# A relational graph layer on one core: the halving of the relation weights made to wait for the last one-hot tiles, and the run counts placed later in the message steps

## The chip, the cores and the metric

The kernel runs on one core of a Trainium2 chip. The metric is the device time of one execution in microseconds. A core has five engines with a queue of instructions each: PE (TensorE, matmuls), DVE (VectorE), ACT (ScalarE), POOL (GpSimd) and SP (SyncE, which here only issues transfers). They meet through semaphores. An instruction that waits holds up everything behind it in its own queue. Matrices are accumulated in PSUM; everything else lies in SBUF.

## The reference

`x` is 50000 rows of 256; there are 12500 edges, sorted by destination, each with one of 8 types.

```python
h = jnp.maximum(_layernorm(x, axis=-1), 0.0)
seg = dst * r + edge_type
sums = jax.ops.segment_sum(h[src], seg, num_segments=n * r)
cnt = jax.ops.segment_sum(jnp.ones_like(src, dtype=x.dtype), seg, num_segments=n * r)
mean = (sums / jnp.maximum(cnt, 1.0)[:, None]).reshape(n, r, fin)
out = jnp.einsum('nri,rio->no', mean, W) + h @ W_root + bias
x = x + relu(out)
```

## The kernel before

The nodes are worked through in 98 steps of 512 rows. Each step has two dense jobs (256 rows each: normalise, transpose, multiply by `W_root`, add to `x`), and some steps have edge jobs too. The steps fall into stages, in this order: 4 PRE steps; 10 SORT steps; 6 LINK steps; 18 MSG (message) steps; 4 BRIDGE steps; 25 AGG steps; the rest is ROOT. Counting is from 0, in steps of a stage and in jobs of a step.

In every job DVE takes the statistics of the rows (`bn_stats`, L656, two steps ahead of their use) and, from the square roots that ACT makes, `rstd` (L664) and `nmean` (L666). ACT normalises into `h` (L562), PE transposes `h` into `psT` (L1079), and ACT copies it to `hT_a` in the short 32-bit form (L570). DVE makes the rest, `hT_b` = `psT` - `hT_a` (L925). PE multiplies `hT_a` by the two halves of the weight and `hT_b` by the first half (L1122 for dense jobs, L1105 for messages). DVE adds the result to `xr` (L935). Some dense jobs are not split this way, and take eight matmul rows in the trace.

The edges are sorted by type in the SORT steps. There are 100 blocks of edges. For each one, GpSimd makes a one-hot matrix `lanes` (L466) and DVE a one-hot matrix `tiles1` (L747); DVE does both for the groups of five that `lanes_on_dve` names. PE multiplies the two (L1068), with every group of five blocks signalled by `s_tile`. In the third step from the end of SORT the eight roundings of the relation weights `w_a` by ACT (L599) are complete. GpSimd makes the second halves, `w_b` = `w_sb` - `w_a` (L471, eight pieces of 128x512), behind its last `lanes` in its queue. `w_sb` lies in the same memory as the gathered rows `gs`. So the first gather waits until all eight halvings are done (`s_halved`) and until DVE has stored the sorted indices `gidx` (L755, `s_gidx`).

In the 18 MSG steps there are five jobs each, in the order E D E D E (E for messages, D for dense). A message step works on six tiles of 128 gathered rows, which GpSimd fetches with one indirect transfer each (L477), into five slots: a slot comes free when its messages are stored (`m_out`). From message step 7 on, two blocks of destination rows (L483) are fetched as well in each step. The statistics of a gathered pair are taken two steps ahead, in jobs 1 and 2, and wait for the gather.

Small jobs on edge lists are laid between these: the table `msg_tasks`, keyed by message step and job, says behind which job DVE runs which one. They count how many edges of the same type and destination there are: scans forward and backward within a block (L808, L817, L821), a carry from block to block, a sum (L866), a product (L869), two reductions (L873) and the reciprocal (L884). PE turns the carries (L1054, `turn_carries`) and the weights (L1059, `turn_weights`) after job 2 of given message steps. DVE copies the turned weights (L888) for use in AGG, and makes a list for GpSimd's scatters (`need_i`).

In AGG, GpSimd fetches messages (L491) and destination rows (L483), PE sums them by a one-hot matrix (L1135), and in the end GpSimd scatters the result rows (L534).

Of the kernel before, what the change touches and what calls it, by code (L numbers as in the profile page):

```python
# [26 lines left out]
BATCH = 5  # L27
# [103 lines left out]
def build(nc, x, src, dst, etype, W, W_root, bias, out):  # L131
# [5 lines left out]
    BLOCK, BLOCKS, TILES, STEPS = pl.BLOCK, pl.BLOCKS, pl.TILES, pl.STEPS  # L137
# [9 lines left out]
    with ctx:  # L147
# [14 lines left out]
        def sem(name):  # L162
            return ctx.enter_context(nc.semaphore(name))
# [127 lines left out]
        s_tile = sem("s_tile")  # L291
# [67 lines left out]
        def part(c):  # L359
            wide = KC * R * F // WPARTS  # L360
            return slice(c * wide, (c + 1) * wide)
# [76 lines left out]
        def _(pool):  # L438
# [24 lines left out]
            for b in range(BLOCKS):  # L463
                if not lanes_on_dve(b // BATCH):
                    wait(pool, s_perm, b + 1 - RING)
                    G.tensor_scalar(lanes[:, b % RING, :], iota_f[:, :], coll[:, b:b + 1], None,  # L466
                                    ALU.is_equal).then_inc(s_lane, 1)

            for c in range(WPARTS):
                pool.wait_ge(s_rounded, c + 1)  # L470
                G.tensor_tensor(w_b[:, part(c)], w_sb[:, part(c)], w_a[:, part(c)].bitcast(F32),  # L471
                                ALU.subtract).then_inc(s_halved, 1)
# [24 lines left out]
            for s in range(MSG0, BRIDGE0):  # L497
                st = pl.step(s)
# [29 lines left out]
            for b in range(pl.FULL):  # L528
                if b % ATILES == 0:
                    edges_done(pool, pl.step(AGG0 + b // ATILES))  # L530
                steps_needed = G.value_load(need_i[0:1, 1, b:b + 1], min_val=1, max_val=STEPS)
# [98 lines left out]
        def _(dve):  # L630
# [265 lines left out]
            def steps_stored():  # L896
# [7 lines left out]
            msg_tasks = {(0, 4): take_destinations, (1, 4): destination_rows, (2, 4): destination_columns,  # L904
                         (3, 4): same_rows, (4, 3): forward_low, (4, 4): forward_high,
                         (5, 3): backward_high, (5, 4): backward_low, (6, 3): clear_carries, (6, 4): run_ends,
                         (7, 3): take_ends, (7, 4): join_blocks, (8, 1): carry_counts,
                         (8, 4): forward_joined, (9, 3): forward_high, (9, 4): take_carried,
                         (10, 3): backward_high, (10, 4): backward_low, (11, 3): both_ways, (11, 4): own_counts,
                         (12, 3): first_counts, (12, 4): last_counts, (13, 1): weights, (13, 4): take_weights,  # L910
                         (14, 3): steps_needed, (14, 4): steps_stored}

            def select(st):
                dve.wait_ge(d_in[st.nth % 2], 16 * (st.nth // 2 + 1))
# [105 lines left out]
        def _(pe):  # L1020
# [7 lines left out]
            def count_types():  # L1028
                from_dve()
                rowtot = total[0:BLOCKS, 0, :]  # L1030
                MM(psP[0:BLOCKS, 0:R], upper[0:BLOCKS, 0:BLOCKS], rowtot, start=True, stop=True)
                MM(psP[:, 16:16 + R], ones[0:BLOCKS, :], rowtot, start=True, stop=True).then_inc(s_pp, 1)

            def turn_rows(*rows_):
                from_dve()
                for i, row in enumerate(rows_):
                    ins = nc.tensor.transpose(psP[:, i * BLOCKS:(i + 1) * BLOCKS], row, ident[0:BLOCKS, 0:BLOCKS])
                ins.then_inc(s_pp, 1)

            def turn_types():  # L1040
                from_dve()
                nc.tensor.transpose(psP[0:1, 0:TILES], tile_col[0:TILES, :], ident[0:TILES, 0:TILES]).then_inc(s_pp, 1)

            def turn_ends():
                from_dve()
                for c in range(4):
                    ins = nc.tensor.transpose(psP[0:R, c * BLOCKS:(c + 1) * BLOCKS], link_col[:, c, :],
                                              ident[0:BLOCKS, 0:BLOCKS])
                ins.then_inc(s_pp, 1)

            def turn_carries():
                from_dve()
                for c in range(2):
                    ins = nc.tensor.transpose(psR[0:BLOCKS, c * R:(c + 1) * R], carry_row[:, 4 + c, :], ident[0:R, 0:R])  # L1054
                ins.then_inc(s_pp, 1)

            def turn_weights():
                from_dve()
                nc.tensor.transpose(psP[:, 0:BLOCKS], roww[:, :], ident[0:BLOCKS, 0:BLOCKS])  # L1059
                nc.tensor.transpose(psP[0:1, BLOCKS:2 * BLOCKS], rowd[:, P - 1:P],  # L1060
                                    ident[0:BLOCKS, 0:BLOCKS]).then_inc(s_pp, 1)

            def permute(b):
                if b % BATCH == 0:
                    pe.wait_ge(s_tile, b // BATCH + 1)
                if not lanes_on_dve(b // BATCH):
                    pe.wait_ge(s_lane, 1 + sum(1 for o in range(b) if not lanes_on_dve(o // BATCH)))
                MM(psR[:, 0:TILES], lanes[:, b % RING, :], tiles1[:, b % RING, :],  # L1068
                   start=(b == 0), stop=(b == BLOCKS - 1)).then_inc(s_perm, 1)

            def turn(j):
                pe.wait_ge(normed, j.n + 1)
                wait(pe, hT_ready, j.n - 1)
                old = pl.job(j.n - 2)
                if old and old.split:
                    pe.wait_ge(hb_ready, old.k + 1)
                for t in range(2):
                    for k in range(KC):
                        ins = nc.tensor.transpose(psT[j.n % 2][:, t * KC + k, :], h[j.n % 2][:, t, k * P:(k + 1) * P],  # L1079
                                                  ident[:, :])  # L1080
                ins.then_inc(turned, 1)

            def types_of(st):
                if st.s == MSG0:
                    pe.wait_ge(s_types, 1)
                    pe.wait_ge(s_halved, WPARTS)
                pack = nc.tensor.value_load(packs_i[0:1, st.nth:st.nth + 1], min_val=0, max_val=(1 << TYPE_BITS * MTILES) - 1)
                return [(pack >> (TYPE_BITS * e)) & (R - 1) for e in range(MTILES)]
# [40 lines left out]
            def join(j, c):  # L1129
                st, b = j.step, j.tile + c  # L1130
                if b % ATILES == 0:
                    pe.wait_ge(s_ready, st.nth + 1)
                    pe.wait_ge(m_in[st.slot], 16 * ATILES * (st.turn + 1))
                pe.wait_ge(carry, b + 1)
                MM(psO[j.n % PSLOTS][:, c, :], smat[st.nth % 2][:, b % ATILES, :], gs[:, st.gm + b % ATILES, :],  # L1135
                   start=False, stop=True, skip_group_check=True).then_inc(joins, 1)
# [6 lines left out]
            for st in pl.steps:  # L1143
                sort = range(st.nth * SORT_BLOCKS, (st.nth + 1) * SORT_BLOCKS) if st.kind == SORT else ()
                if st.kind == MSG:
                    types_now = types_of(st)
                for b in sort[:SORT_BLOCKS // 2]:
                    permute(b)
                for i, j in enumerate(st.jobs):
                    if pl.job(j.n + 1):  # L1150
                        turn(pl.job(j.n + 1))
                    product(j, types_now)
                    before = pl.job(j.n - 1)
                    if before and before.agg:
                        join(before, 1)
                    if i == 1 and st.s == 0:
                        count_types()
                    if i == 0 and st.s == PRE_STEPS - 1:
                        turn_rows(rowpf[:, 0, :], rowpf[:, 1, :], rows[:, :])
                    if i == 0 and st.s == LINK0 + 2:  # L1160
                        turn_types()
                    if i == 2 and st.kind == MSG:
                        if st.nth == 2:
                            turn_rows(rowg[:, :], rowp[:, :], rowo[:, :], rowd[:, 0:P])
                        if st.nth == 7:
                            turn_ends()
                        if st.nth == 8:
                            turn_carries()
                        if st.nth == 13:
                            turn_weights()  # L1170
                    if i == 0:
                        for b in sort[SORT_BLOCKS // 2:]:
                            permute(b)
# [21 lines left out]
```

## Time and profile before

| | us |
|---|---|
| time, median of 3 | 719.18 |
| lowest and highest | 716.22, 721.18 |
| the profiled execution | 721.9 |
| its span, first to last instruction | 720.1 |

| engine | busy us | share of the span | instructions |
|---|---|---|---|
| PE | 675.9 | 94% | 5241 |
| PE weight load | 647.6 | 90% | 5241 |
| DVE | 641.9 | 89% | 1377 |
| ACT | 600.2 | 83% | 1283 |
| POOL | 463.9 | 64% | 527 |

The profile is of one execution. Times inside it count from the start of its span. A row of a timeline gives start and duration of an instruction, or of several alike, and in brackets how long the engine was idle before it, and what ended that. Matmul durations overlap a little. PEclk is TensorE's granted clock as a share of full speed.

### The profile page before, as it was taken

To read this page: it belongs to the slowest core of one execution; us is meant where nothing else is said; L and a number is where in the kernel's file an instruction comes from. 1 tells how busy PE (TensorE), PEld (TensorE's weight loads), DVE (VectorE), ACT (ScalarE), POOL (GpSimd) and SP (SyncE) were. 2 spreads that over 40 slices of the span, in tenths; PEclk is the share of its full clock that TensorE was granted. 3 is DMA by queue.
4 is the path that set the end of the run, shared out by engine and by line. 5 is a ranking of instruction groups with operands and counts; after the bars stand their busy time and mean duration, and the time that the engine had idled before them with its cause. 6 is when DMAs were issued, how large, how long until landed. Compare 5 with 4: busy or idle time off the path is not lost.

```text
span 720.1 us, 16599 instructions
## 1 busy us (share of the span) xinstructions
PE 675.9 (94%) x5241; PEld 647.6 (90%) x5241; DVE 641.9 (89%) x1377; ACT 600.2 (83%) x1283; POOL 463.9 (64%) x527
## 2 busy tenths in 40 slices
PE   4899969999999997999999999999999999999990
PEld 3689959899999997998999999999999999999990
DVE  6999988988999996869999999999999889999980
ACT  4577748999999995999888888988888889999970
POOL 2099945756777777505777777777777777772221
PEclk9999989999999998999999999999999999999995
DMA  6754537987888876959787777777877779998741
GB/s 218 266 214 160 176 110 243 330 280 253 292 275 304 280 260 207 295 184 326 261 251 249 232 229 250 246 245 237 249 251 232 234 250 351 361 361 309 254 173 51
DMA packets 68617, 179.16 MB, mean 249 GB/s; under 512 B 10461, under 2 KB 27256, under 8 KB 68534
## 3 DMA queue, kind: packets, MB, share of 16 engines
q1 hardware_dynamic: 48582, 125.53, 50.2%
q0 software_dynamic: 19536, 51.79, 23.7%
q8 instruction: 46, 0.75, 0.4%
q10 hardware_dynamic: 416, 0.79, 0.3%
q14 instruction: 37, 0.30, 0.1%
HBM read 101.08 MB, written 78.56 MB: 249 GB/s over the span
## 4 chain that ended last, share of the span: by engine, by line
PE 65%; DVE 15%; POOL 9%; issue 4%; DMA 3%; ACT 2%; SPq 0%; POOLq 0%; ACTq 0%; DVEq 0%
PE psO L1122 38%; PE psT L1079 13%; POOL gs L477 7%; PE psO L1135 6%; PE psO L1105 5%; DVE tiles L747 5%; DVE raw L656 3%; DVE xr L935 3%; PE psO L1111 3%; POOL orow L483 2%; DVE hT_b L925 1%; DMA gs<-in_x_dram,gidx 1%; DMA xr<-in_x_dram 1%; DMA msgs<-gs 1%; ACT h L562 1%
## 5 line engine op out<-in xcount | busy, mean ns | idle before, releaser
L562 ACT ACTIVATE h<-xr,nmean,rstd 128x256 f32<-128x256 f32 x392 | 212.4, 591 | 31.1 <-DVE nmean L666 30.9
L925 DVE TENSOR_TENSOR hT_b<-psT,hT_a 128x512 fp32r<-128x512 f32 x274 | 187.3, 684 | 29.5 <-ACT hT_a L570 26.8
L1079 PE MATMUL psT<-ident,h 128*128 128x128 f32 x1200 | 182.4, 275 | 11.8 <-ACT h L562 11.8
L570 ACT ACTIVATE hT_a<-psT 128x512 fp32r<-128x512 f32 x274 | 161.3, 589 | 27.2 <-PE psT L1079 23.6
L1122 PE MATMUL psO<-wr_a,hT_a 128*128 128x256 f32 x880 | 171.0, 316 | 0.2 <-ACT hT_a L570 0.2
L1079 PEld LDWEIGHTS psT<-ident,h 128*128 128x128 f32 x1200 | 144.3, 142 | 24.2 <-issue 9.7
L1122 PE MATMUL psO<-wr_a,hT_b 128*128 128x256 f32 x880 | 142.8, 285 | 5.2 <-DVE hT_b L925 5.2
L534 POOL DMA_INDIRECT out_dram<-orow,oidx x99 | 97.7, 987 | 70.1 <-issue 34.9
L477 POOL DMA_INDIRECT gs<-in_x_dram,gidx x108 | 106.4, 985 | 54.3 <-issue 31.1
L1122 PE MATMUL psO<-wr_b,hT_a 128*128 128x256 f32 x880 | 141.1, 283 | 0.0
L935 DVE SCALAR_TENSOR_TENSOR xr<-psO,xr 128x512 f32<-128x512 f32 x196 | 133.8, 683 | 7.4 <-PE psO L1122 6.7
L1122 PEld LDWEIGHTS psO<-wr_a,hT_a 128*128 128x128 f32 x880 | 128.2, 190 | 5.4 <-ACT hT_a L570 0.7
L491 POOL DMA_INDIRECT gs<-msgs,midx x100 | 95.0, 950 | 58.0 <-issue 30.2
L656 DVE BATCH_NORM_STATS2 raw<-xr 128x6 f32<-128x512 f32 x196 | 128.7, 699 | 3.0 <-DMA xr<-in_x_dram 2.9
L1122 PEld LDWEIGHTS psO<-wr_a,hT_b 128*128 128x128 f32 x880 | 121.5, 192 | 6.6 <-DVE hT_b L925 6.4
L1122 PEld LDWEIGHTS psO<-wr_b,hT_a 128*128 128x128 f32 x880 | 120.1, 190 | 0.0
L483 POOL DMA_INDIRECT orow<-in_x_dram,gidx x100 | 98.2, 982 | 30.5 <-issue 29.9
L466 POOL TENSOR_SCALAR lanes<-iota_f,coll 128x128 f32<-128x128 f32 x90 | 53.1, 609 | 31.6 <-DVE coll L736 31.6
L590 ACT ACTIVATE psO<-bias_two 128x512 f32<-128x512 f32 x121 | 71.8, 593 | 0.0
L562 ACT ACTIVATE h<-orow,nmean,rstd 128x256 f32<-128x256 f32 x100 | 54.4, 592 | 16.3 <-DVE nmean L672 16.3
L1135 PE MATMUL psO<-gs,smat 128*128 128x256 f32 x200 | 59.4, 378 | 0.5 <-DVE gs L964 0.5
L562 ACT ACTIVATE h<-gs,nmean,rstd 128x256 f32<-128x256 f32 x108 | 58.8, 596 | 0.2
(177 smaller groups left out, 825.5 us busy)
## 6 DMA issues: line engine op xcount, KB each, us to landing
out_dram<-xr SPq DMA_DIRECT2D x98, 512.0 KB, 3.6
xr<-in_x_dram SPq DMA_DIRECT2D x97, 512.0 KB, 6.2
msgs<-gs SPq DMA_DIRECT2D x18, 768.0 KB, 5.3
smat<-dsts SPq DMA_DIRECT2D x25, 256.0 KB, 5.9
gs<-in_L_gnn_W_dram SPq DMA_DIRECT2D x2, 1024.0 KB, 13.0
gs<-in_x_dram,gidx POOLq DMA_INDIRECT x108
orow<-in_x_dram,gidx POOLq DMA_INDIRECT x100, 4.7
gs<-msgs,midx POOLq DMA_INDIRECT x100, 4.9
```

The costliest lines, as they stand in the source:

```text
L477: G.indirect_dma_start(out=gs[:, st.gx + k, :], out_offset=None, in_=x[:, :], in_offset=bass.IndirectOffsetOnAxis(ap=gidx[:, c:c + 1], axi ...
L483: G.indirect_dma_start(out=orow[:, place(b), :], out_offset=None, in_=x[:, :], in_offset=bass.IndirectOffsetOnAxis(ap=gidx[:, TILES + b:TI ...
L491: G.indirect_dma_start(out=gs[:, st.gm + k, :], out_offset=None, in_=msgs[:, :], in_offset=bass.IndirectOffsetOnAxis(ap=midx[:, c:c + 1], ...
L534: G.indirect_dma_start(out=out[:, :], out_offset=bass.IndirectOffsetOnAxis(ap=oidx[:, b:b + 1], axis=0), in_=orow[:, place(b), :], in_offs ...
L562: ins = A.activation(h[j.n % 2][:, c, :], rows1, ACT.Relu, scale=rstd[u][:, t:t + 1], bias=nmean[u][:, t:t + 1])
L570: A.activation(into[j.n % 2][:, :, :], psT[j.n % 2][:, :, :], ACT.Copy).then_inc(hT_ready, 1)
L656: ins = V.bn_stats(raw[st.s % 2][:, 2 * q:2 * q + 2, :].rearrange("p t c -> p (t c)"), rows2.rearrange("p t f -> p f t"))
L925: V.tensor_tensor(hT_b[j.n % 2][:, :, :], psT[j.n % 2][:, :, :], hT_a[j.n % 2][:, :, :].bitcast(F32), ALU.subtract).then_inc(hb_ready, 1)
L935: V.scalar_tensor_tensor(out=rows2, in0=psO[v][:, :, :], scalar=0.0, in1=rows2, op0=ALU.max, op1=ALU.add).then_inc(fin_d, 1)
L1079: ins = nc.tensor.transpose(psT[j.n % 2][:, t * KC + k, :], h[j.n % 2][:, t, k * P:(k + 1) * P], ident[:, :])
L1122: ins = MM(psO[v][:, t, :], left[u][:, t * KC + k, :], right[:, k, :], start=False, stop=(not j.agg and i == len(terms) - 1 and t == 1 and ...
L1135: MM(psO[j.n % PSLOTS][:, c, :], smat[st.nth % 2][:, b % ATILES, :], gs[:, st.gm + b % ATILES, :], start=False, stop=True, skip_group_chec ...
```

## The change

Two things are changed. First, GpSimd waits, between its last `lanes` and the first halving of the weights, until DVE has written the last group of one-hot tiles (`s_tile` at 20). Second, in `msg_tasks` the pieces of the run counts from `carry_counts` on are laid one job to two steps later, and PE turns the carries in message step 9 instead of 8, and the weights in 15 instead of 13.

```diff
                     G.tensor_scalar(lanes[:, b % RING, :], iota_f[:, :], coll[:, b:b + 1], None,
                                     ALU.is_equal).then_inc(s_lane, 1)
 
+
+            pool.wait_ge(s_tile, BLOCKS // BATCH)
             for c in range(WPARTS):
                 pool.wait_ge(s_rounded, c + 1)
                 G.tensor_tensor(w_b[:, part(c)], w_sb[:, part(c)], w_a[:, part(c)].bitcast(F32),
@@
-                         (7, 3): take_ends, (7, 4): join_blocks, (8, 1): carry_counts,
-                         (8, 4): forward_joined, (9, 3): forward_high, (9, 4): take_carried,
-                         (10, 3): backward_high, (10, 4): backward_low, (11, 3): both_ways, (11, 4): own_counts,
-                         (12, 3): first_counts, (12, 4): last_counts, (13, 1): weights, (13, 4): take_weights,
-                         (14, 3): steps_needed, (14, 4): steps_stored}
+                         (7, 3): take_ends, (7, 4): join_blocks, (8, 4): carry_counts,
+                         (9, 3): forward_joined, (9, 4): forward_high, (10, 3): take_carried,
+                         (10, 4): backward_high, (11, 3): backward_low, (11, 4): both_ways, (12, 4): own_counts,
+                         (13, 3): first_counts, (13, 4): last_counts, (14, 4): weights, (15, 4): take_weights,
+                         (16, 3): steps_needed, (16, 4): steps_stored}
@@
-                        if st.nth == 8:
+                        if st.nth == 9:
                             turn_carries()
-                        if st.nth == 13:
+                        if st.nth == 15:
                             turn_weights()
```

The changed kernel has two lines more, so each line number behind the first edit is higher by two. GpSimd's queue at the end of SORT, before:

```order
L466 TENSOR_SCALAR lanes<-iota_f,coll 128x128 [waits s_perm] x70
L471 TENSOR_TENSOR w_b<-gs,w_a 128x512 [waits s_rounded] x8
L477 DMA gs<-in_x_dram,gidx 128x256 [waits s_gidx,s_halved]
L477 DMA gs<-in_x_dram,gidx 128x256 x29
L477 DMA gs<-in_x_dram,gidx 128x256 [waits m_out0]
```

And now:

```order
L466 TENSOR_SCALAR lanes<-iota_f,coll 128x128 [waits s_perm] x70
L473 TENSOR_TENSOR w_b<-gs,w_a 128x512 [waits s_rounded,s_tile]
L473 TENSOR_TENSOR w_b<-gs,w_a 128x512 [waits s_rounded] x7
L479 DMA gs<-in_x_dram,gidx 128x256 [waits s_gidx,s_halved]
L479 DMA gs<-in_x_dram,gidx 128x256 x29
```

Only the wait on `s_tile` is new; the gathers still stand behind the halvings. The second place is message step 13 on DVE, jobs 1 and 2, where the statistics of the gathered rows of step 15 wait for their slot (`g_in0`). Before:

```order
L935 SCALAR_TENSOR_TENSOR xr<-psO,xr 128x512 [waits prods]
L656 BN_STATS raw<-gs 128x6 [waits g_in0]
L882 TENSOR_SCALAR roww<-roww 100x128
L883 MEMSET roww 100x1 [waits s_c]
L884 RECIPROCAL roww<-roww 100x128 [waits s_c]
L925 TENSOR_TENSOR hT_b<-psT,hT_a 128x512 [waits prods,hT_ready]
L656 BN_STATS raw<-gs 128x6 x2
```

And now, at the same jobs and those behind them:

```order
L937 SCALAR_TENSOR_TENSOR xr<-psO,xr 128x512 [waits prods]
L658 BN_STATS raw<-gs 128x6 [waits g_in0]
L927 TENSOR_TENSOR hT_b<-psT,hT_a 128x512 [waits prods,hT_ready]
L658 BN_STATS raw<-gs 128x6 x2
L927 TENSOR_TENSOR hT_b<-psT,hT_a 128x512 [waits prods,hT_ready]
L937 SCALAR_TENSOR_TENSOR xr<-psO,xr 128x512 [waits prods]
L875 TENSOR_REDUCE roww<-rank 100x64
```

The reciprocal has left this place, and the two reductions that stood a step earlier come behind job 3. The third place is PE after job 2 of message step 13, before:

```order
L1105 MATMUL psO<-w_a,hT_b 128x256 [waits hb_ready]
L1105 MATMUL psO<-w_a,hT_b 128x256 x3
L1059 MATMUL psP<-ident,roww 128x100 [waits s_pv]
L1060 MATMUL psP<-ident,rowd 1x100
L1079 MATMUL psT<-ident,h 128x128 [waits hb_ready,hT_ready,normed]
L1079 MATMUL psT<-ident,h 128x128 x3
```

Now the same rows, as L1107, L1061, L1062 and L1081, stand after job 2 of message step 15, and in step 13 the transposes follow directly on the message's last matmuls:

```order
L1107 MATMUL psO<-w_a,hT_b 128x256 [waits hb_ready]
L1107 MATMUL psO<-w_a,hT_b 128x256 x3
L1061 MATMUL psP<-ident,roww 128x100 [waits s_pv]
L1062 MATMUL psP<-ident,rowd 1x100
L1081 MATMUL psT<-ident,h 128x128 [waits hb_ready,hT_ready,normed]
L1081 MATMUL psT<-ident,h 128x128 x3
```

What moved is the wait on `s_pv`, the semaphore with which DVE says that the weights are there: by two message steps.

## Rows read from the trace of the kernel before

**Rows 1.** The page: granted clock in 40 slices of 18 us; chain by engine.

```profile
PEclk9999989999999998999999999999999999999995
...
PE 65%; DVE 15%; POOL 9%; issue 4%; DMA 3%; ACT 2%; SPq 0%; POOLq 0%; ACTq 0%; DVEq 0%
```

**Rows 2.** Timeline of DVE, end of SORT: start us, duration us, instruction, count.

```profile
84.82 1.46 DVE L747 TENSOR_SCALAR tiles<-iota_f,colq,cols_ 128x108 f32<-128x108 f32 x5
...
88.61 4.25 DVE L747 TENSOR_SCALAR tiles<-iota_f,colq,cols_ 128x108 f32<-128x108 f32 x5
...
92.98 1.05 DVE L666 SCALAR_TENSOR_TENSOR nmean<-raw,rstd 128x4 f32<-128x4 f32 x1
93.95 0.68 DVE L935 SCALAR_TENSOR_TENSOR xr<-psO,xr 128x512 f32<-128x512 f32 x1
94.55 4.69 DVE L747 TENSOR_SCALAR tiles<-iota_f,colq,cols_ 128x108 f32<-128x108 f32 x5
...
101.57 1.30 DVE L747 TENSOR_SCALAR tiles<-iota_f,colq,cols_ 128x108 f32<-128x108 f32 x5
...
102.99 0.16 DVE L666 SCALAR_TENSOR_TENSOR nmean<-raw,rstd 128x4 f32<-128x4 f32 x1
```

**Rows 3.** Timeline of GpSimd, end of SORT and first gather.

```profile
89.06 9.87 POOL L471 TENSOR_TENSOR w_b<-gs,w_a 128x512 fp32r<-128x512 f32 x8
112.95 1.18 POOL L477 DMA_INDIRECT gs<-in_x_dram,gidx  x1 [14.02 <-DVE gidx L755]
```

**Rows 4.** Timeline of PE, end of SORT.

```profile
90.26 1.89 PE L1122 MATMUL psO<-wr_sb,hT 128*128 128x256 f32 x8
...
101.10 1.22 PE L1122 MATMUL psO<-wr_a,hT_b 128*128 128x256 f32 x4 [4.20 <-DVE hT_b L925]
102.12 2.30 PE L1068 MATMUL psR<-tiles,lanes 128*128 128x108 f32 x10
...
105.06 3.07 PE L1122 MATMUL psO<-wr_sb,hT 128*128 128x256 f32 x8
```

**Rows 5.** Windows: stretch, length, busy us of each engine, granted clock, DMA share, GB/s.

```profile
100.00:105.00 5.00, 3.90 (x18) 3.90 (x19) 4.93 (x13) 2.37 (x5) 0.00 (x0) 0.56 0.09 36
...
271.00:281.00 10.00, 6.22 (x32) 5.82 (x31) 5.47 (x10) 3.22 (x7) 7.56 (x9) 0.68 0.57 188
```

**Rows 6.** Timeline of PE, job 0 of message steps 13, 14, 15; the turn; step 15's job 3.

```profile
265.94 0.95 PE L1105 MATMUL psO<-w_a,hT_a 128*128 x4
...
275.54 0.43 PE L1059 MATMUL psP<-ident,roww 100*128 100x100 f32 x1 [3.78 <-DVE roww L884]
...
282.81 0.72 PE L1105 MATMUL psO<-w_a,hT_a 128*128 x4
...
292.52 0.72 PE L1105 MATMUL psO<-w_a,hT_a 128*128 x4
...
299.56 0.64 PE L1122 MATMUL psO<-wr_a,hT_b 128*128 128x256 f32 x4
```

**Rows 7.** Timeline of DVE: statistics of gathered rows, end of LINK and message step 13.

```profile
134.34 1.90 DVE L656 BATCH_NORM_STATS2 raw<-gs 128x6 f32<-128x512 f32 x3
...
273.54 0.70 DVE L656 BATCH_NORM_STATS2 raw<-gs 128x6 f32<-128x512 f32 x1 [2.04 <-DMA gs<-in_x_dram,gidx]
```

**Rows 8.** Timeline of GpSimd: gathers of the message steps, first fetch of messages.

```profile
126.99 0.95 POOL L477 DMA_INDIRECT gs<-in_x_dram,gidx  x1 [0.31 <-issue]
...
183.56 0.94 POOL L477 DMA_INDIRECT gs<-in_x_dram,gidx  x1 [1.13 <-DMA msgs<-gs]
...
257.47 1.55 POOL L483 DMA_INDIRECT orow<-in_x_dram,gidx  x1 [0.30 <-issue]
...
286.88 0.95 POOL L477 DMA_INDIRECT gs<-in_x_dram,gidx  x1 [0.31 <-issue]
...
328.15 0.95 POOL L491 DMA_INDIRECT gs<-msgs,midx  x1 [27.79 <-DMA msgs<-gs]
```

**Rows 9.** The chain that ended last, step 15's last gather: start us, length us.

```profile
266.84 6.67 DMA gs<-in_x_dram,gidx
```

## Prediction

> **What bounds the kernel now.** I read four views, in this order. The page's slices and its chain first: TensorE's granted clock is full everywhere but in a few slices, one of them the sixth (90 to 108 us), and the chain runs 65% of the span over PE and 15% over DVE [rows 1]. So time is lost where PE stands still, and the question is where that is. The timelines of the engines around the sixth slice answer it first. There DVE is the engine that sets the pace: it has no idle time between its rows. Five one-hot tiles (L747) take it 1.46 us while GpSimd writes its lanes, but the next two fives take 4.25 and 4.69 us, and a tiny `nmean` (L666) takes 1.05 us instead of 0.16. The last five, at 101.57, take 1.30 us [rows 2]. GpSimd's timeline shows what lies beside them: the eight halvings of the relation weights (L471) run from 89.06 to 98.93, one behind the other, and after that GpSimd stands idle 14.02 us until the gather indices exist [rows 3]. PE pays for it: it stands 4.20 us until a `hT_b` comes, and then works near the lower of its two clock levels (1.2 and 2.4 GHz; the granted mean is 0.56 of full from 100 to 105 us), so that a group of eight takes 3.07 us where it took 1.89 before the stand, and one of ten 2.30 [rows 4, 5].
>
> The second place is message step 13. The weight turn (L1059) stands in PE's queue behind job 2 of that step, and PE waits 3.78 us for it; the granted mean from 271 to 281 us is 0.68 [rows 5, 6]. From job 0 of step 13 (265.94) to job 0 of step 14 (282.81) are 16.87 us; the next step takes 9.71 [rows 6]. The reciprocal that PE waits for (L884) is itself queued on DVE behind the statistics of the gathered rows of step 15, which stood 2.04 us for their gather [rows 7].
>
> **The change part by part.**
>
> *A. The halvings wait for the last one-hot tiles.* No instruction is added or removed, only the wait. Beside an idle GpSimd the tile fives cost 1.30 us. So DVE gains (4.25 - 1.30) + (4.69 - 1.30) + (1.05 - 0.16) = 7.2 us, all of it on the path, since DVE is gapless there [rows 2]. The 4.20 us stand of PE is part of these 7.2, not more. Without the stand the clock should hold: the x10 and x8 groups alone are then 1.0 (2.30 against an estimated 1.3, which is 2.30 times 0.56) and 1.2 us (3.07 - 1.89) shorter [rows 4]; I take 2.2 us. Bounds: 0, if ACT or DVE set the pace there at once, and 3.2 with the transposes between them counted too.
>
> The halvings now start when the last tile is written, about 102.8 - 7.2 = 95.6, and take the same 9.87 us, to 105.5; that is 6.6 to 7.4 us ahead of the gather start of 112.95, and I take the gathers at 106.3, so 6.65 us earlier [rows 3]. Under them now lie other DVE instructions: `bn_stats`, `hT_b`, `xr` and two `nmean`. Of these, only `nmean` was seen to suffer beside a halving (1.05 us); `xr` at 93.95 kept its usual 0.68 [rows 2]. Two `nmean` at +0.89 are 1.8 us, of which the second has PE work in front of it; I take a loss of 1.0, bounds 0 and 1.8. For `bn_stats` beside a halving there is no row: bounds are nothing and the +0.6 us each of a tile (3.39 / 5); I take nothing, as it is nearest to the undisturbed `xr`, which like it has one of its inputs at most in SBUF and 512 elements to a partition.
>
> The Trainium skill, "SBUF — State Buffer", section "Who interferes with whom", says that DVE and GpSimd share a port pair as an exclusive lock, which a DVE instruction with two SBUF inputs asks for and one with a single SBUF input outside the 2-port modes doesn't. By it both `nmean` would be held for up to a whole halving (2 x 1.1 = 2.2 us lost, time 708.2), and `bn_stats` not at all; the trace agrees in that one `nmean` was held 0.89 us.
>
> The gathers then gain less than PE does (6.65 against 7.2 + 2.2 - 1.0 = 8.4). The tightest need is that of the second gather: its last transfer was issued at 126.99 and DVE read the rows at 134.34 without a wait, 7.35 us later [rows 7, 8]. That room shrinks by 1.75 to 5.6 us. A landing was 6.67 us in the chain (the piece at 266.84) [rows 9]. So DVE waits about 1.1 us there; I take 1.0 off. **A = 7.2 + 2.2 - 1.0 - 1.0 = 7.4 us.** From here on GpSimd follows PE again: it waited 1.13 us for a stored message block at 183.56, the last such wait that counts [rows 8].
>
> *B. The run counts come later.* DVE's scans and sums keep their durations. They move by one job to two steps; the weights are now made at the end of step 14 and turned in step 15, one step's worth of work after they exist. So PE's 3.78 us wait goes, and the 0.50 us one for the carries as well. But the 2.04 us for the gather stay: they were ahead of the weights in DVE's queue, and the next `hT_b` stands behind them too. PE alone could win 16.87 - 9.71 = 7.16 us. What limits it is GpSimd, which from 183.56 on waits for nobody (1.25 us a gather, 8 a step, 10.0 us, against PE's 9.71). The last gather of step 17 is issued at 286.88 [rows 8]; with 6.67 us [rows 9] it lands at 293.55. Behind it are one `bn_stats` (0.70 us) [rows 7] and one `hT_b` (about as long): 294.9. PE's matmul that needs this `hT_b` ran at 299.56 [rows 6]. So 4.7 us are to be had there. The scans that collide with GpSimd's gathers (1.55 instead of 0.95 at 257.47 [rows 8]) stay six in number; the sixth, `own_counts`, moves from ahead of the last gathers of step 15 to about their end, worth 0 to 0.6. I take 0.1. **B = 4.8 us**, bounds 2.0 (PE still stands 3 us and drops its clock once) and 7.2.
>
> Nothing is laid past the queues of SP. The later consumers of the weights are far off: GpSimd needs them after the message gathers, which began at 328.15 after 27.79 us idle for the last message store [rows 8], and that release moves with PE. The remaining stages are PE's own work or start from it, so I let the whole gain through.
>
> Sum: 7.4 + 4.8 = 12.2 us. Against the profiled execution: 720.1 span (721.9 with what lies around it) to 707.9 (709.7). Its own time lies 2.7 above the median of 719.18; the median goes to 719.2 - 12.2 = **707.0 us**.
>
> **Rivals.**
> 1. *The halvings slow other work (0.12).* Six `bn_stats` reads at +0.6 and the two `nmean` in full: 3.6 + 0.8 off A; 711.4. For it: `bn_stats` reads and writes SBUF as the tiles do, and those suffered. Against it: the undisturbed 0.68 of `xr` beside the halvings [rows 2].
> 2. *The gather wait takes the place of the weight turn (0.10).* If PE stands about 3 us at step 13 or 14 for `hT_b` the clock falls again, as it did after 4.20 and 3.78: B = 2.0, 709.8. For it: 2.04 us are there already. Against it: PE has two thirds of a product that needs no `hT_b`, about 1.4 us, ahead.
> 3. *All of B (0.08).* Gathers land in 5 us rather than 6.67: B = 7.2, 704.6, and down to 702 if the clock's 3.2 us come too.
> 4. *No effect (0.04).* The end is set by GpSimd's scatters or by the DMA queues and not by these waits: 719. Against it: the idle 27.79 us at 328.15, which says that GpSimd follows PE.
> 5. *Slower (0.02).* The halvings get interleaved with DVE's work and stretch, so the first gathers come late. At twice the 1.23 us each (9.87 / 8) they end at 115.3, the gathers start 3 us later than before, of which 0.7 is room (7.35 - 6.67); DVE stands some 10 us near 124, and PE drops its clock (3 us more): A = -2.3 - 3 = -5.3, and with B the time is 719.7. So it decides from about 2.5 us each; at 3.1 us each the gathers start 5 us later still, and the time is 724.7. Against it: beside ten tiles the eight took no more than 9.87 us [rows 3].
>
> **How the numbers follow.** The forecast has 0.64. Its own spread is from the clock's 0 to 3.2, the collisions' 0 to 1.8, the early gather's 0 to 2 and B's 4 to 6: 703 to 711. With rivals 1 to 3 the range is 702 to 713. A measurement of this kernel can tell about 1% (7.2 us) from no change: faster means under 712.0. That takes in 0.62 of the forecast, all of rival 3, and most of 1 and 2: 0.87. Within 1%: 0.11. Slower: 0.02.
>
> **What would show it.** After the change: every L747 five near 1.3 us from 88.6 on, the halvings from about 95.6 with unchanged length, no PE stand over 1 us before 100 us, full clock in the sixth slice; the first gather near 106; L1061 (the weight turn) without a wait; the DVE wait for the gathers of step 15 still there, at 2 us or some more, and perhaps one of about 1 us near the first message steps. Wrong would be: `bn_stats` longer than 0.7 us beside halvings (rival 1), a clock under 0.9 in the windows of steps 13 and 14 (rival 2), or a gather start later than 108.

## The result, and the profile after

| | us |
|---|---|
| changed kernel, median of 8 | 712.83 |
| kernel before, median of 8 on the same chip | 719.94 |
| ratio, 95% interval | 0.9905, 0.9884 to 0.9925 |
| profiled execution of the changed kernel, and its span | 712.93, 711.1 |

The kernel became 7.1 us faster by the medians, 0.95% by the ratio (0.75 to 1.16%). The forecast was 12.2 us. Between the two profiled executions the difference of the spans is 9.0 us: that of the kernel before took 721.9 us, 2.0 above its median of 719.94, and that of the changed kernel 0.1 above its own.

The page of the changed kernel, to be read beside [rows 1]: the digit of the sixth slice has gone from 8 to 9, and so has that of the sixteenth. The chain now runs over GpSimd for 14% of the span, where it was 9%.

```profile
PEclk9999999999999999999999999999999999999996
...
PE 59%; POOL 14%; DVE 13%; issue 5%; DMA 4%; ACT 3%; SPq 0%; POOLq 0%; DVEq 0%; ACTq 0%
```

The timeline of DVE, changed kernel (start us, duration us), answers to [rows 2] and [rows 7]:

```profile
88.70 1.31 DVE L749 TENSOR_SCALAR tiles<-iota_f,colq,cols_ 128x108 f32<-128x108 f32 x5
...
90.81 1.31 DVE L749 TENSOR_SCALAR tiles<-iota_f,colq,cols_ 128x108 f32<-128x108 f32 x5
...
95.88 1.25 DVE L668 SCALAR_TENSOR_TENSOR nmean<-raw,rstd 128x4 f32<-128x4 f32 x1
...
97.65 1.29 DVE L658 BATCH_NORM_STATS2 raw<-xr 128x6 f32<-128x512 f32 x2
...
104.95 0.90 DVE L668 SCALAR_TENSOR_TENSOR nmean<-raw,rstd 128x4 f32<-128x4 f32 x1
...
127.08 1.91 DVE L658 BATCH_NORM_STATS2 raw<-gs 128x6 f32<-128x512 f32 x3 [1.55 <-DMA gs<-in_x_dram,gidx]
...
288.01 0.70 DVE L658 BATCH_NORM_STATS2 raw<-gs 128x6 f32<-128x512 f32 x1 [3.98 <-DMA gs<-in_x_dram,gidx]
```

The tiles take 1.31 us a five, two `nmean` run into the halvings (1.25 and 0.90 us), and `bn_stats` doesn't suffer (1.29 us for two). The sorted indices came at 102.15, 9.6 us earlier than before. The wait for gathers in step 13 is gone. In its place DVE stands 3.98 us at message step 15, for the gathers of step 17.

GpSimd's timeline, changed kernel, beside [rows 3] and [rows 8]:

```profile
95.84 9.99 POOL L473 TENSOR_TENSOR w_b<-gs,w_a 128x512 fp32r<-128x512 f32 x8 [6.67 <-DVE tiles L749]
106.12 1.18 POOL L479 DMA_INDIRECT gs<-in_x_dram,gidx  x1 [0.29 <-POOL w_b L473]
...
177.19 0.94 POOL L479 DMA_INDIRECT gs<-in_x_dram,gidx  x1 [0.56 <-DMA msgs<-gs]
...
251.10 1.61 POOL L485 DMA_INDIRECT orow<-in_x_dram,gidx  x1 [0.30 <-issue]
```

PE's timeline, changed kernel, beside [rows 4] and [rows 6]: jobs 0 and 2 of message step 0, job 0 of step 15, the weight turn, and the stand behind it.

```profile
130.06 1.00 PE L1107 MATMUL psO<-w_a,hT_a 128*128 x4 [1.78 <-ACT hT_a L572]
...
135.83 0.72 PE L1107 MATMUL psO<-w_a,hT_a 128*128 x4
...
279.25 0.72 PE L1107 MATMUL psO<-w_a,hT_a 128*128 x4
...
284.68 0.25 PE L1061 MATMUL psP<-ident,roww 100*128 100x100 f32 x1
...
289.35 1.22 PE L1124 MATMUL psO<-wr_a,hT_b 128*128 128x256 f32 x4 [2.73 <-DVE hT_b L927]
...
291.08 1.20 PE L1107 MATMUL psO<-w_a,hT_a 128*128 x4
```

Three windows (length, busy us by engine, granted clock, DMA share, GB/s), beside [rows 5]. The clock is at its upper level from 90 to 108 us. It is at 0.50, the lower of its two levels (1.2 of 2.4 GHz), in two places: from 132 to 135 us, about 2 us behind the end of the 1.78 us stand, and after the 2.73 us stand. The slices of the page hide both, as each of the two slices still has a mean of 0.90.

```profile
90.00:108.00 18.00, 18.00 (x143) 17.39 (x142) 17.45 (x40) 14.95 (x32) 11.56 (x10) 1.00 0.50 176
...
132.00:135.00 3.00, 3.00 (x15) 2.85 (x15) 1.91 (x4) 2.32 (x5) 2.22 (x3) 0.50 0.94 315
...
289.00:292.00 3.00, 2.65 (x12) 2.65 (x13) 2.71 (x5) 0.54 (x2) 2.09 (x4) 0.50 0.87 330
```

The ledger of the profiled pair reads: job 0 of message step 0 came 7.25 us earlier (137.31 before, 130.06 now), but job 2 of that step only 5.7 us (141.49 before, 135.83 now), as PE went over these jobs at the lower clock. Job 0 of step 15 came 13.3 us earlier (292.52 in [rows 6], 279.25 now), and the first summing matmul of AGG 8.7 us (it was at 341.44). So 7.6 us were won within the message steps, about as much as the gap of 16.87 - 9.71 in [rows 6] and the 0.50 us wait for the carries together, and 4.6 of them were given back from step 15 on.

```profile
332.74 0.67 PE L1137 MATMUL psO<-gs,smat 128*128 128x256 f32 x2 [0.54 <-DVE gs L966]
```

What gave them back is shown by the chain, changed kernel: the last gather of step 17, start and length.

```profile
279.36 8.62 DMA gs<-in_x_dram,gidx
```

### The profile page after: what moved, and what is told of

Read it like the earlier page. It is cut to its first block, busy times and chain, and to the rows that moved or that the text cites. A ratio compares the mean times of both kernels' runs of the same rounds, so it can differ in the third digit from the quotient of the medians.

```text
span 711.1 us, 16600 instructions
## 1 busy us (share of the span) xinstructions
PE 672.6 (95%) x5241; PEld 645.1 (91%) x5241; DVE 634.8 (89%) x1377; ACT 599.8 (84%) x1283; POOL 462.1 (65%) x527
## 4 chain that ended last, share of the span: by engine, by line
PE 59%; POOL 14%; DVE 13%; issue 5%; DMA 4%; ACT 3%; SPq 0%; POOLq 0%; DVEq 0%; ACTq 0%
PE psO L1124 35%; PE psT L1081 12%; POOL gs L479 10%; PE psO L1137 6%; DVE tiles L749 4%; PE psO L1107 3%; PE psO L1113 3%; DVE raw L658 3%; DVE xr L937 3%; POOL orow L485 3%; DMA gs<-in_x_dram,gidx 2%; POOL w_b L473 1%; ACT h L564 1%; DVE hT_b L927 1%; DMA xr<-in_x_dram 1%
## 5 line engine op out<-in xcount | busy, mean ns | idle before, releaser
L1081 PE MATMUL psT<-ident,h 128*128 128x128 f32 x1200 | 182.0, 275 | 10.8 <-ACT h L564 10.8
L1081 PEld LDWEIGHTS psT<-ident,h 128*128 128x128 f32 x1200 | 143.9, 142 | 23.1 <-issue 9.7
L485 POOL DMA_INDIRECT orow<-in_x_dram,gidx x100 | 96.3, 963 | 30.5 <-issue 30.2
```

Of the source, the lines that this page charges most:

```text
L485: G.indirect_dma_start(out=orow[:, place(b), :], out_offset=None, in_=x[:, :], in_offset=bass.IndirectOffsetOnAxis(ap=gidx[:, TILES + b:TI ...
```

## The experiments

Each ratio is to the kernel before, run on the same chip.

Theory 1: GpSimd's row of transfers in the message steps sets when they may end. With two destination blocks a step it has 8 transfers (10.0 us) against PE's 9.7, so a PE that comes earlier only meets the last gathers. The rival, theory 2: the parts of the change add, and the later counts lose something of their own.

### Each part alone

*halving_only*, the kernel before with the first part of the change:

```diff
+            pool.wait_ge(s_tile, BLOCKS // BATCH)
             for c in range(WPARTS):
```

> The wait of the halvings on the last one-hot tiles, without the later counts. Theory 1 (GpSimd's row of gathers sets when the message steps may end, so the two parts of the change share one limit): job 0 of message step 0 comes 7.2 us earlier, as in the changed kernel; step 13 shows the wait for the weight turn again, 3 to 4 us, with the clock at its lower level behind it; the time is 6 to 7.5 us under the kernel before. Theory 2 (the parts add, and the later counts lose something of their own): 7.2 us or more, 0 to 2 us better than the whole change.

Measured: 713.52 us, ratio 0.9918 (0.9901 to 0.9935), 5.9 us faster by the ratio. Job 0 of message step 0 is at 129.75. In DVE's and PE's timelines the turn's wait is back, in nearly the size of [rows 6], and the last gather is late by 0.94 us too:

```profile
265.93 0.70 DVE L657 BATCH_NORM_STATS2 raw<-gs 128x6 f32<-128x512 f32 x1 [2.01 <-DMA gs<-in_x_dram,gidx]
...
289.42 0.71 DVE L657 BATCH_NORM_STATS2 raw<-gs 128x6 f32<-128x512 f32 x1 [0.94 <-DMA gs<-in_x_dram,gidx]
```

```profile
267.93 0.30 PE L1060 MATMUL psP<-ident,roww 100*128 100x100 f32 x1 [3.74 <-DVE roww L885]
```

The clock stayed up in the first message steps here (job 2 of step 0 follows job 0 by 4.20 us; in the changed kernel by 5.77). The halvings' wait alone is most of the whole change (0.9918 against 0.9905), just under the 6 to 7.5 us of theory 1 and well under theory 2's 7.2.

*counts_only*, the changed kernel without it:

```diff
-            pool.wait_ge(s_tile, BLOCKS // BATCH)
             for c in range(WPARTS):
```

> The later counts, without the wait of the halvings. Theory 1: the weight turn waits for nothing, job 0 of step 15 comes some 6 us earlier, but then DVE stands 2 to 4 us for the gathers of step 17 and PE about 2 to 3 us behind it; 1 to 3 us under the kernel before. The sum of my prediction says 4.8 us under it. Theory 2: no gain or slower, with the loss in the stretch of the moved scans and not at a gather.

Measured: 718.7 us, ratio 0.9981 (0.9967 to 0.9996), 1.4 us faster. The turn waits for nothing, and DVE and PE stand at step 15 instead, more than I had expected, for a gather that takes longer still to land (first fence: the chain, start and length):

```profile
283.71 9.41 DMA gs<-in_x_dram,gidx
```

```profile
293.15 0.70 DVE L656 BATCH_NORM_STATS2 raw<-gs 128x6 f32<-128x512 f32 x1 [4.73 <-DMA gs<-in_x_dram,gidx]
```

```profile
294.49 0.74 PE L1122 MATMUL psO<-wr_a,hT_b 128*128 128x256 f32 x4 [3.48 <-DVE hT_b L925]
```

So the loss is at a gather, as theory 1 has it, and not in the stretch of the moved scans. The forecast's 4.8 us (a ratio of 0.9933) lies outside the interval.

### GpSimd's row made shorter

The 22 destination blocks that lay between the message gathers are issued behind them; GpSimd has idle time there (27.79 us in [rows 8]).

```diff
-AHEAD0, AHEAD = 7, 2
+AHEAD0, AHEAD = 7, 0
```

*both_late_blocks*, on the changed kernel:

> The whole change, and GpSimd issues the 22 destination blocks that were laid between the message gathers of steps 7 to 17 behind the last of these gathers (two blocks a step become none; the same 30 transfers are issued before the first fetch of messages). Theory 1: a step's gathers then take 7.5 us of GpSimd's time against 9.7 of PE, DVE's wait of 3.98 us and PE's of 2.73 us at step 15 go, the clock stays up; 4 to 5.5 us under the changed kernel, 11 to 13 under the one before. Theory 2: within 1 us of the changed kernel.

Measured: 706.24 us, ratio 0.9816 (0.9801 to 0.9831), 13.2 us faster than before and 6.4 us faster than the changed kernel by the ratios, somewhat more than the 4 to 5.5 expected. In the waits from 176 to 280 us GpSimd now waits for PE's messages nine times, where the changed kernel has one such wait of 0.6 us; and the page's chain is PE's:

```profile
POOL gs L479 <- DMA msgs<-gs: 20.1, 9, 3.8
```

```profile
PE 77%; DVE 13%; POOL 3%; DMA 2%; issue 2%; ACT 2%; SPq 0%; POOLq 0%; ACTq 0%; DVEq 0%
```

DVE waits for no gather in the message steps. This settles for theory 1. It has the lowest ratio of all, though the interval of the kernel with one block a step, below, overlaps with its own.

*before_late_blocks*, on the kernel before:

> The kernel before, with the destination blocks behind the message gathers. Theory 1: the 2.04 us that DVE stands for the gathers of step 15 go, and with them most of the wait for the weight turn, since the reciprocal was queued behind them: 1 to 2 us of the 3.78 stay, as the reciprocal is laid one job ahead of its turn; 3 to 5 us under the kernel before. If the place of the counts is a cause by itself, the turn still waits over 3 us and the time stays.

Measured: 715.87 us, ratio 0.9941 (0.9929 to 0.9954), 4.2 us faster. The turn's wait fell from 3.78 to 1.66 us, and the clock stayed up around it:

```profile
272.65 0.31 PE L1059 MATMUL psP<-ident,roww 100*128 100x100 f32 x1 [1.66 <-DVE roww L884]
```

```profile
268.00:280.00 12.00, 10.34 (x88) 10.06 (x87) 10.19 (x21) 9.38 (x20) 6.88 (x9) 1.00 0.78 195
```

So more than half of the wait that I had put down to the place of the counts was the late gather ahead of them in DVE's queue.

*halving_late_blocks* and *counts_late_blocks*, the same edit on each part alone:

> The halvings' wait and the late destination blocks, without the later counts. Against the whole change with late blocks (706.2 in its own comparison) this gives the worth of the later counts when no gather is late. Theory 1: the weight turn waits 1.5 to 2 us, as in the kernel before with late blocks, plus 0.5 for the carries and some of the lower clock; 2 to 4 us over 706.2, so 708 to 710.

> The later counts and the late destination blocks, without the wait of the halvings. Against the whole change with late blocks this gives the worth of the halvings' wait when GpSimd's gathers limit nothing behind it: 7 to 8 us over 706.2, so 713 to 714.5, with no wait of DVE for a gather in the message steps.

Measured: 708.8 us, ratio 0.9856 (0.9831 to 0.9881), and 713.44 us, ratio 0.9919 (0.99 to 0.9939). The waits from 110 to 330 us, first with the counts in their old place, where the weight turn waits, then in their new one, where PE's longest sum is small:

```profile
PE psP L1060 <- DVE roww L885: 1.7, 1, 1.7
```

```profile
PE psO L1122 <- DVE hT_b L925: 0.8, 3, 0.4
```

Ratios to the kernel before:

| | neither part | halvings' wait | later counts | both |
|---|---|---|---|---|
| two blocks a step | 1 | 0.9918 | 0.9981 | 0.9905 |
| blocks late | 0.9941 | 0.9856 | 0.9919 | 0.9816 |

With GpSimd out of the way the halvings' wait is worth 0.0085 to 0.0103 (6.1 to 7.4 us, of 719.9), the counts 0.0022 to 0.0040 (1.6 to 2.9 us). The smaller worth of the counts is from intervals that overlap, the larger from two that just meet. With two blocks a step the counts behind the halvings' wait are worth 0.0013 (0.9 us), which is inside the intervals.

*both_one_block*, one block a step between the gathers:

```diff
-AHEAD0, AHEAD = 7, 2
+AHEAD0, AHEAD = 7, 1
```

> The whole change with one destination block a step instead of two between the message gathers, the rest behind them. GpSimd then has 7 transfers a step, 8.8 us of its time against 9.7 of PE. Theory 1 has a threshold there: below PE's 9.7 us a step no gather comes late, so the time is that of the whole change with all blocks late, 0.98 of the kernel before (706), and not half way between 712.8 and 706.2.

Measured: 707.67 us, ratio 0.9825 (0.9805 to 0.9846). DVE takes the rows of step 17 without a wait:

```profile
283.20 0.72 DVE L658 BATCH_NORM_STATS2 raw<-gs 128x6 f32<-128x512 f32 x1
```

It is with the late blocks and not half way (0.9861, outside the interval), so what counts is whether GpSimd's step is shorter than PE's. A quicker landing with less traffic isn't needed to explain it: the last gather of step 17 was issued at 271.17, 12.0 us ahead of this read, which leaves room for every landing of this gather seen with two blocks a step. The longest, 10.1 us, is in *halving_only* (issued at 279.27, read at 289.42).

### Why the last gather landed so late

My sum had 6.67 us for the landing, the changed kernel 8.62.

*both_loads_held*:

```diff
+                held = (MSG0 + 13, MSG0 + 14)
+                if st.s in held:
+                    return
+                if st.s == MSG0 + 15:
+                    for s in held:
+                        load_x(s + XRING)
                 if st.s + XRING < STEPS:
                     load_x(st.s + XRING)
```

> The whole change, and SP holds back two loads of x (the ones it issues in message steps 14 and 15, for nodes needed more than six steps later) until step 16. In the changed kernel the last gather of step 17 was issued at 279.36 and landed 8.62 us later, beside a load issued at 280.26. If the load is what makes it land late (contention on the DMA engines), the landing takes 5 to 7 us, DVE's wait falls from 3.98 to 1 to 2.5 us, PE's from 2.73 to under 1.5, and with the clock kept up the time is 2 to 4 us under the changed kernel. If the landing is late for another reason, all stays within 1 us.

Measured: 710.86 us, ratio 0.9882 (0.9861 to 0.9904), which overlaps with that of the changed kernel. The profiled execution was the slowest of the six (713.17). In it the landing, by the chain, hardly moved, nor did DVE's wait:

```profile
279.89 8.52 DMA gs<-in_x_dram,gidx
```

```profile
288.43 0.70 DVE L664 BATCH_NORM_STATS2 raw<-gs 128x6 f32<-128x512 f32 x1 [3.83 <-DMA gs<-in_x_dram,gidx]
```

*both_store_held* (the loop over `m` issues the held store and the step's own):

```diff
-                if st.kind == MSG:
+                if st.kind == MSG and st.nth != 14:
                     edges_done(sp, st)
-                    sp.dma_start(msgs[st.nth * MTILES * P:(st.nth + 1) * MTILES * P, :].rearrange("(k p) f -> p k f", k=MTILES),
-                                 gs[:, st.gx:st.gx + MTILES, :]).then_inc(m_out[st.slot], 16)
+                    for m in ([pl.step(st.s - 1)] if st.nth == 15 else []) + [st]:
+                        sp.dma_start(msgs[m.nth * MTILES * P:(m.nth + 1) * MTILES * P, :].rearrange("(k p) f -> p k f", k=MTILES),
+                                     gs[:, m.gx:m.gx + MTILES, :]).then_inc(m_out[m.slot], 16)
```

> The whole change, and SP holds back the store of message step 14 (768 KB, issued at 279.77 in the changed kernel, 0.4 us behind the last gather of step 17) until step 15's. The held x loads left the landing at 8.52 us. If the store is what the gather queues beside, the landing falls to 5 to 7 us, DVE's wait for it to 1 to 2.5 us, and the time by 1 to 4 us against the changed kernel. If the landing stays above 8 us, it is set in GpSimd's own row of transfers or by the load before.

Measured: 712.19 us, ratio 0.9892 (0.9875 to 0.9909). The landing was not shorter:

```profile
277.06 9.06 DMA gs<-in_x_dram,gidx
```

So in the profiled executions neither the x loads nor the store, held back alone, shortened the landing. No run holds both back. In the last kernel the x load of the step was issued about 0.8 us ahead of the gather, so it isn't a run without any transfer beside it. With the held loads only the slowest execution was profiled, so a shorter landing in the others isn't excluded. The DMA engines were busy over all of these landings: mean share 0.99 over the 6.67 us of [rows 9], 0.96 over the 8.62 us. But they moved 350 GB/s in the first and 220 in the second, and only 188 in the kernel before over the same length behind its last gather of step 17, issued at 286.88 ([rows 8]). What makes this landing long stays open.

### The tiles beside the halvings

*both_tile19*:

```diff
-            pool.wait_ge(s_tile, BLOCKS // BATCH)
+            pool.wait_ge(s_tile, BLOCKS // BATCH - 1)
```

> The whole change, but the halvings wait for the last group of one-hot tiles but one (s_tile at 19 instead of 20), so the last five tiles lie beside them again. If each five of tiles beside the halvings costs DVE 3.0 to 3.4 us, the last five take 4.2 to 4.7 us instead of 1.3, the sorted indices come 2 to 4 us later than in the changed kernel, and the halvings end about 3.6 us earlier. The gathers then start at the later of the two, about 104 to 105. The time is between 1 us under and 3 us over the changed kernel: the gathers' earlier start takes DVE's 1.55 us wait for them away. If the tiles weren't what the halvings slow, the tiles keep their 1.3 us and it is 2 us faster.

Measured: 713.84 us, ratio 0.9935 (0.9915 to 0.9955). The interval overlaps with that of the changed kernel (0.9884 to 0.9925), so it is not shown to be slower. The last five tiles took 5.26 us (timeline of DVE), more than the two fives of [rows 2] and than the 4.7 expected:

```profile
94.28 5.26 DVE L749 TENSOR_SCALAR tiles<-iota_f,colq,cols_ 128x108 f32<-128x108 f32 x5
```

So it is the tiles that the halvings slow; what the early gather gave was no more than the tiles cost. The profiled execution of this kernel was the fastest of seven (710.33). In its chain, PE's timeline and a window, the last gather of step 17 lands in 7.39 us, the stand at step 15 is 1.51 us, and the clock doesn't fall:

```profile
279.04 7.39 DMA gs<-in_x_dram,gidx
```

```profile
287.80 0.74 PE L1124 MATMUL psO<-wr_a,hT_b 128*128 128x256 f32 x4 [1.51 <-DVE hT_b L927]
```

```profile
286.00:296.00 10.00, 8.49 (x68) 7.94 (x67) 8.35 (x17) 7.25 (x16) 4.96 (x6) 1.00 1.04 377
```

## Why the prediction missed, step by step

**The direction held, and part A up to message step 0.** DVE's tiles, the start of the halvings (95.84 against 95.6), their length (9.99 against 9.87), the first gather (106.12 against 106.3), and the full clock came as worked out. The indices came 9.6 us earlier, where 8.4 was the sum before the gather wait. Off this go the second `nmean` (0.74 us), which comes behind the indices, and the gather wait, 1.55 us on DVE and 1.78 on PE, where 1.1 was worked out and 1.0 taken. So the misses nearly cancel: A was put at 7.4 us and job 0 of message step 0 came 7.25 us earlier. What the sum left out is the clock behind that wait. In the profiled execution it fell, and A was down to 5.7 us by job 2. It didn't fall in *halving_only*, so this is not a cost of every execution; the table puts the halvings' wait at 6.1 to 7.4 us when nothing behind it limits.

**The collisions** were as the rows had it: `nmean` was held 1.09 and 0.74 us, `xr` and `bn_stats` not. So the larger part of rival 1, the slower `bn_stats`, is out; its two `nmean` in full did come. The Trainium skill ("SBUF — State Buffer", "Who interferes with whom") says that a DVE instruction with two SBUF inputs contends with a GpSimd instruction that reads SBUF, and one with at most one SBUF input, outside the 2-port modes, doesn't. The trace agrees for these three.

**Part B is the step that failed.** The sum had 4.8 us. The profiled pair shows 8.7 - 5.7 = 3.0, and by the ratios the later counts gave 1.4 us alone and 0.9 on top of the halvings' wait. The sum went by gather 17: issue, landing, one `bn_stats`, one `hT_b`, PE's matmul at 299.56 in [rows 6]. With A, that matmul was to come 7.4 + 4.7 = 12.1 us earlier. It is now at 289.35, 10.2 us earlier, though the gather was issued in time (279.36 against 286.88, 7.5 us earlier). The term that was mis-sized is "with 6.67 us it lands": the landing took 8.62, 1.95 more, which is all that was missing there. The 6.67 us were those of step 15's last gather; for step 17's the runs with two blocks a step show 7.39 to 10.1.

The second error is in the same step: I took PE's arrival at this matmul as the gain. But PE stood 2.73 us ahead of it and went on at the lower clock, groups of four taking 1.20 to 1.22 us against 0.72 to 0.74, and 10.2 - 8.7 = 1.5 us more were given back. That is rival 2, "the gather wait takes the place of the weight turn", for which 0.10 was too small a chance; it came at step 15 and not at 13 or 14. I had looked for DVE's 2.04 us to stay at step 13. But the gathers of step 15, the last of them issued at 259.27, had landed when DVE read them at 264.40, 5.1 us later, and all of the lateness was met two steps on. Why this landing was short and that of step 17 long, no run shows.

**The cause named for the old stall was half of it.** Late gather and early reciprocal each made part of the 3.78 us; the late blocks alone took 2.1 us off it. The bound of 7.16 us for B, from 16.87 - 9.71, counted GpSimd's share too. By the table the later counts are worth 1.6 to 2.9 us when no gather is late.

**The rest** was passed through: from AGG0 on nothing of the 8.7 us was lost in the profiled pair (9.0 at the end). The medians differ by 7.1, 1.9 us less. That is a further miss of the forecast: it took the stalls of an execution above the median for those of the median. Some of this lies ahead of the message steps. There the kernel before, *counts_only*, *before_late_blocks* and *counts_late_blocks* do the same work, and job 0 of message step 0 is at 137.31 in the first and at 136.01 to 136.72 in the others. Where the rest lies is open.

## What to carry to other kernels

Where a wait is to be removed, find the queue behind it that has the longest period a step, and sum its slack up to the end of the stage: two parts that are each worth something share what that queue leaves. Here GpSimd's 10.0 us a step against PE's 9.7 was the number to act on, and moving 22 transfers that were not urgent behind the urgent ones gave 0.0089 of the time on top. A transfer's landing should enter such a sum with its spread (7.39 to 10.1 us here for one gather), and a stand of PE with the price of the slower matmuls that can follow it (1.5 to 1.6 us here). A profile's slices are too coarse to show that; look at short windows behind each stand.

## What the runs showed of the hardware

GpSimd's two kinds of work act differently on the same tiles of DVE. Beside `lanes` (TENSOR_SCALAR, 0.6 us) five tiles take 1.46 us in [rows 2], beside nothing 1.31, beside the halvings (TENSOR_TENSOR, 1.25 us) 4.25 to 5.26. I had not expected so small an effect of the first.

The two long `nmean` of the changed kernel end where a halving ends: 95.88 + 1.25 = 97.13 against 97.11 (95.84 + 1.27), and 104.95 + 0.90 = 105.85 against 105.83 (104.53 + 1.30). A third, at 100.67, met only the last 0.16 us of a halving (99.53 + 1.30 = 100.83) and took 0.18 us, little more than alone. So each ended with the halving that it met, and was held by what was left of it.

GpSimd's issue of an indirect transfer is longer beside a DVE addition of two SBUF tensors: its row at 251.10, shown above, took 1.61 us instead of 0.95 while DVE's timeline has

```profile
250.68 1.22 DVE L868 TENSOR_TENSOR rank<-rank,back 100x1024 f32<-100x1024 f32 x1
```

The same addition stands beside an issue of 1.74 us in the kernel before, and of 1.61 us in *counts_only*. The Trainium skill ("SBUF — State Buffer", "Who interferes with whom") infers that such an instruction doesn't hold up the making of descriptors. The measurement says otherwise here.

PE's clock was at its upper level behind stands of 1.45, 1.51 and 1.66 us, and at its lower behind those of 2.73, 3.48, 3.78 and 4.20 us. In between it went either way: it was at 0.50 soon behind the 1.78 us stand of the changed kernel, and stayed at 1.00 (windows from 128 to 137 us) behind one of 2.22 us at the same place in *both_one_block*.

Gathers landed 6.67 us after the start of their issue in [rows 9], and 8.62, 8.52, 9.06, 9.41 and 7.39 us at step 17 of five kernels.
